# Softmax division moved from the probabilities to the outputs in two of four attentions

## What was changed

In the four-head attentions the exponentials are no longer normalised. The unused 16 columns beside each head's values are ones in place of zeros, so that the matmul with the values leaves the sums of the exponentials in the output rows beside the values. Once per batch a matmul with a 0/1 matrix spreads those sums over the 128 rows into the bank M, ScalarE makes exp(-ln(sum)) of them in two operations, GpSimd multiplies `o_s` by this factor, and the projection follows one step later than before. The logarithm and the exponential share a function table, which the norm ahead of each attention loads. The unrolled steps ahead of the loop grow by one and the loop makes two turns in place of three.

```diff
@@ -652,6 +652,7 @@
     c.add("centre", 128)
     c.add("selector", 16 * 128 // 2)
     c.add("ident", 128)
+    c.add("sums", 128)
     for e in (8, 16):
         c.add(f"rank{e}", e)
     for n in ("f0_gamma", "f0_beta", "a2_gamma", "a2_beta", "f3_gamma", "f3_beta"):
@@ -828,6 +829,8 @@
             top = [sb(f"m{p}", [128, NV]) for p in range(2)]
             total = [sb(f"t{p}", [128, NV]) for p in range(2)]
             inv = [sb(f"i{p}", [128, NV]) for p in range(2)]
+            late = a["proj"]
+            factor = sb("f", [128, G, TOK]) if late else None
             o_s = [sb(f"o{p}", [128, G, TOK]) for p in range(2)]
             mask = sb("mask", [128, H])
             rscale = sb("rscale", [128, 1])
@@ -851,9 +854,9 @@
                                  "o_copied", "projected", "added_in"))
 
 
-            scored, pos_added, maxed, exped, inverted, normalised, turned, turned_a, turned_v, valued = (
+            scored, pos_added, maxed, exped, inverted, normalised, turned, turned_a, turned_v, valued, summed, logged = (
                 sem(n) for n in ("scored", "pos_added", "maxed", "exped", "inverted", "normalised", "turned", "turned_a",
-                                 "turned_v", "valued"))
+                                 "turned_v", "valued", "summed", "logged"))
             if pos:
                 skew = nc.dram_tensor(f"skew{L}", (8, NH, TOK * (TOK + 1)), F32, kind="Internal").ap()
                 shifted = [sb(f"sh{p}", [128, NV, TOK]) for p in range(4)]
@@ -877,7 +880,7 @@
                 def _(pool):
                     for p in range(2):
                         for t in range(2):
-                            pool.memset(vz[p][t][:, :, :], 0.0).then_inc(set_up, 1)
+                            pool.memset(vz[p][t][:, :, :], 1.0 if late else 0.0).then_inc(set_up, 1)
                     if pos:
                         for m in range(NI):
                             pool.memset(padded[m][:, :, 0:1], 0.0).then_inc(set_up, 1)
@@ -1002,9 +1005,9 @@
 
             n_items, per_turn = 8 * NI, 2 * NI
             V_AHEAD = 3 if a["proj"] else 2
-            FIRST, START = -4, 3
+            FIRST, START = -4, 4 if a["proj"] else 3
             TURNS = (n_items - START - 5) // per_turn
-            END = n_items + (NI - 2 if a["proj"] else 0)
+            END = n_items + (NI - 1 if a["proj"] else 0)
 
             class At:
 
@@ -1063,6 +1066,12 @@
                             for v in range(masked_here, H):
                                 op = pool.tensor_scalar(qz[p][:, v, :], qs[p][:, :], mask[:, v:v + 1], None, ALU.mult)
                             op.then_inc(masked_pool, 1)
+                        if late and at.batch(2, back=2):
+                            b, p = at.batch(2, back=2)
+                            here = settle(pool, b + 1)
+                            pool.wait_ge(self.ready[0], self.ready[1])
+                            pool.wait_ge(inverted, here)
+                            pool.tensor_tensor(o_s[p][:, :, :], o_s[p][:, :, :], factor[:, :, :], ALU.mult).then_inc(normalised, 1)
 
                     step(At(None, FIRST - 1))
                     run(pool, step)
@@ -1111,7 +1120,10 @@
                         if at.item(1):
                             u, x = at.item(1)
                             n = place(x)[2]
-                            pe.wait_ge(normalised, u + 1)
+                            if late:
+                                pe.wait_ge(exped, SLACK + u + 1)
+                            else:
+                                pe.wait_ge(normalised, u + 1)
                             pe.wait_ge(turned_a, SLACK + u)
                             pe.wait_ge(turned_v, SLACK + u)
                             for t in range(2):
@@ -1127,12 +1139,9 @@
                                 mm = pe.matmul(V[0:QN[t], 128 * t:128 * t + 128], xb[p][:, QO[t]:QO[t] + QN[t]],
                                                self.w(L + "wv"), start=True, stop=True)
                             mm.then_inc(v_ready, 1)
-                        if a["proj"] and at.batch(2, back=2):
-                            b, p = at.batch(2, back=2)
-                            pe.wait_ge(o_copied, SLACK + b + 1)
-                            pe.wait_ge(added_in, SLACK + b)
-
-                            pe.wait_ge(v_placed, SLACK + (min(b + 3, 8) if at.i is None else b + 3))
+                        if late and at.batch(1, back=2):
+                            b, p = at.batch(1, back=2)
+                            pe.wait_ge(normalised, b + 1)
                             for g in range(G):
                                 mm = pe.matmul(M[:, 0:TOK], self.w(L + "wo", 128 * g, 128), o_s[p][:, g, :], start=g == 0, stop=g == G - 1)
                             mm.then_inc(projected, 1)
@@ -1152,6 +1161,14 @@
                                     mm = pe.matmul(O[TILE * v:TILE * v + TILE, g, QO[t]:QO[t] + n], vz[p][k][0:QN[k], head, :],
                                                    probT[x % 2][k][0:QN[k], v, 0:n], start=k == 0, stop=k == 1)
                             mm.then_inc(valued, 1)
+                        if late and at.batch(3, back=2):
+                            b, p = at.batch(3, back=2)
+                            pe.wait_ge(o_copied, SLACK + b + 1)
+                            pe.wait_ge(added_in, SLACK + b)
+
+                            pe.wait_ge(v_placed, SLACK + (min(b + 3, 8) if at.i is None else b + 3))
+                            pe.matmul(M[:, 0:G * TOK], self.w("sums"), o_s[p][:, :, :].rearrange("p g n -> p (g n)"), start=True,
+                                      stop=True).then_inc(summed, 1)
 
                     run(pe, step)
 
@@ -1186,7 +1203,7 @@
                                 dve.tensor_reduce(top[x % 2][0:n, :].rearrange("p (a v) -> p a v", a=nb),
                                                   s_view(x, n).rearrange("p a (v n) -> p a v n", v=NE), AX.X, ALU.max,
                                                   negate=True).then_inc(maxed, 1)
-                        if at.item(2):
+                        if not late and at.item(2):
                             u, x = at.item(2)
                             n = place(x)[2]
                             dve.wait_ge(exped, SLACK + u + 1)
@@ -1240,6 +1257,14 @@
                             act.activation(probT[x % 2][0][0:QN[0], :, 0:n],
                                            T[0:QN[0], 0, 0:NV * QW].rearrange("p (v n) -> p v n", n=QW)[:, :, 0:n],
                                            ACT.Copy).then_inc(turned_a, 1)
+                        if late and at.batch(2, back=2):
+                            b, p = at.batch(2, back=2)
+                            act.wait_ge(summed, b + 1)
+                            act.wait_ge(normalised, b)
+                            act.activation(factor[:, :, :], M[:, 0:G * TOK].rearrange("p (g n) -> p g n", g=G),
+                                           ACT.Ln).then_inc(logged, 1)
+                            act.wait_ge(logged, b + 1)
+                            act.activation(factor[:, :, :], factor[:, :, :], ACT.Exp, scale=-1.0).then_inc(inverted, 1)
                         if at.item(3):
                             u, x = at.item(3)
                             n = place(x)[2]
@@ -1247,8 +1272,11 @@
                             act.wait_ge(turned, SLACK + u - 1)
                             for v in range(NV):
                                 src = score[x % 2][0:n, v, :] if pos else S[x % 2][0:n, v // NE, (v % NE) * TOK:(v % NE) * TOK + TOK]
-                                op = act.activation(prob[x % 2][0:n, v, :], src, ACT.Exp, bias=top[x % 2][0:n, v:v + 1],
-                                                    accum_out=total[x % 2][0:n, v:v + 1])
+                                if late:
+                                    op = act.activation(prob[x % 2][0:n, v, :], src, ACT.Exp, bias=top[x % 2][0:n, v:v + 1])
+                                else:
+                                    op = act.activation(prob[x % 2][0:n, v, :], src, ACT.Exp, bias=top[x % 2][0:n, v:v + 1],
+                                                        accum_out=total[x % 2][0:n, v:v + 1])
                             op.then_inc(exped, 1)
 
                     run(act, step)
@@ -1642,6 +1670,7 @@
     diag("mean", np.full((64, 64), 1 / 64, f))
     diag("centre", np.eye(64, dtype=f) - np.full((64, 64), 1 / 64, f))
     at("ident")[:] = np.eye(128, dtype=f)
+    at("sums")[32 * (np.arange(128) // 32) + 16, np.arange(128)] = 1
     ones = np.zeros((128, 16, 128), np.uint16)
     for s in range(3):
         for h in range(2):
```

## The program it belongs to

```python
# L0 (L2 is alike, with a relative position score added before the softmax)
attn = jnp.einsum('bhnd,bhmd->bhnm', q, k) * SCALE
attn = jax.nn.softmax(attn, axis=-1)
out = jnp.einsum('bhnm,bhmd->bhnd', attn, v)
out = out.transpose(0, 2, 1, 3).reshape(B, N, C)
return jnp.einsum('bnc,oc->bno', out, W_proj) + b_proj
```

## Where the time went without the edit

| | us |
|---|---|
| median of 3 runs | 2928.83 (2925.82 to 2935.7) |
| the profiled execution | 2943.42, of it span 2940.9 |
| busy over the span | PE 2456.2, DVE 2438.4, ACT 1516.5, POOL 1924.3 |
| first-layer attention, main loop | about 2040 to 2164 of the span |
| third-layer attention, main loop | about 2448 to 2590 of the span |

### Its profile

How to read it: one execution, slowest core, us unless ns; L and a number is a source line. 1 busy time by engine, 2 the same in 40 slices (tenths; PEclk the granted TensorE clock), 3 DMA queues, 4 the chain that set the end, 5 groups by cost and what they waited for, 6 DMA issues and landing times. The chain is left out here.

```text
span 2940.9 us, 37752 instructions
## 1 busy us (share of the span) xinstructions
PE 2456.2 (84%) x12089; PEld 882.5 (30%) x12089; DVE 2438.4 (83%) x2557; ACT 1516.5 (52%) x3014; POOL 1924.3 (65%) x1455
## 2 busy tenths in 40 slices
PE   6888888888888888888888888877888886889898
PEld 2222222222222222222222222213653434542432
DVE  4999999999999999999999988896745556832555
ACT  4444544544444454555555455544655644555565
POOL 4999999999999999999999988895100001000000
PEclk8999999999999999999999989898878998789999
DMA  4223232323232323233332313422000024200000
GB/s 157 92 87 104 76 109 71 108 74 106 78 103 76 105 74 105 82 117 101 87 107 75 100 53 95 107 69 86 1 1 1 1 62 123 61 1 1 1 1 11
DMA packets 100446, 210.94 MB, mean 72 GB/s; under 512 B 15088, under 2 KB 45808, under 8 KB 99632
## 3 DMA queue, kind: packets, MB, share of 16 engines
q1 hardware_dynamic: 100272, 208.82, 24.2%
HBM read 176.34 MB, written 32.42 MB: 71 GB/s over the span
## 5 line engine op out<-in xcount | busy, mean ns | idle before, releaser
L602 POOL TENSOR_TENSOR ssm_weighed<-ssm_state,ssm_c_rep 128x750 f32<-128x750 f32 (+2 forms) x960 | 1361.2, 1434 | 107.8 <-DVE ssm_state L561 101.6
L509 ACT ACTIVATE work<-work,a_neg 128x750 f32<-128x750 f32 (+3 forms) x960 | 784.2, 817 | 718.9 <-PE work L316 712.3
L316 PE MATMUL work<-ssm_stack,ssm_weights 96*128 96x512 bf16 (+3 forms) x2867 | 731.5, 337 | 325.5 <-DVE ssm_state L561 302.9
L561 DVE TENSOR_TENSOR_SCAN ssm_state<-work,ssm_dbx 128x750 f32<-128x750 f32 (+2 forms) x576 | 904.4, 1596 | 19.9 <-ACT work L511 13.8
L366 PE MATMUL ysum<-ssm_weighed,ssm_weights 128*64 128x375 f32 (+1 forms) x3584 | 809.3, 531 | 0.0
L561 DVE TENSOR_TENSOR_SCAN ssm_state<-work,ssm_pool_dbx 128x750 f32<-128x750 f32 (+2 forms) x384 | 616.4, 1605 | 11.5 <-ACT work L511 9.5
L592 POOL TENSOR_TENSOR ssm_pool_dbx<-ssm_rows_in,ssm_b_rep 128x750 f32<-128x750 f32 (+2 forms) x384 | 547.6, 1426 | 38.0 <-DMA ssm_rows_in<-dx_rows 38.0
L544 DVE TENSOR_TENSOR ssm_dbx<-work,ssm_b_rep 128x750 f32<-128x750 f32 (+2 forms) x576 | 497.5, 864 | 39.8 <-PE work L316 39.4
L316 PEld LDWEIGHTS work<-ssm_stack,ssm_weights 96*128 96x128 bf16 x2867 | 185.4, 99 | 1101.9 <-DVE ssm_state L561 689.1
L366 PEld LDWEIGHTS ysum<-ssm_weighed,ssm_weights 128*64 128x64 f32 x3584 | 182.1, 138 | 286.8 <-issue 256.9
L461 ACT ACTIVATE ssm_part<-ysum 128x375 bf16<-128x375 f32 (+1 forms) x140 | 67.6, 484 | 123.9 <-PE ysum L310 123.9
(11 more groups left out here) (439 smaller groups left out, 2661.1 us busy)
## 6 DMA issues: line engine op xcount, KB each, us to landing
ssm_rows_in<-dx_rows SPq DMA_DIRECT2D x614, 187.5 KB, 3.3
split<-ssm_part SPq DMA_DIRECT2D x60, 281.2 KB, 4.1
ssm_stack<-split SPq DMA_DIRECT2D x30, 562.5 KB, 6.9
ssm_rows_in<-dx_rows SPq DMA_DIRECT2D x52, 187.0 KB, 3.3
ssm_rows_in<-dx_rows SPq DMA_DIRECT2D x102, 93.5 KB, 2.7
skewL<-atL2pad SPq DMA_DIRECT2D x16, 282.0 KB, 3.6
dx_rows<-ssm_delta_x SPq DMA_DIRECT2D x12, 375.0 KB, 2.5
atL2sh<-skewL SPq DMA_DIRECT2D x16, 280.5 KB, 3.1
```

Source lines behind the costliest of these rows:

```text
L316: mm = pe.matmul(work[:, start + a:start + b], selector[:, 128 * (k % 16):128 * (k % 16) + 128], stack[gr.i % 2][k // 16][:, 2 * h + t, a: ...
L509: op = act.activation(later, later, ACT.Exp, scale=a_neg[:, PAIRS * gr.layer + k:PAIRS * gr.layer + k + 1])
L561: dve.tensor_tensor_scan(state[u % RING][:, 0:gr.width], work[:, at:at + gr.width], source[:, 0:gr.width], 0.0, ALU.mult, ALU.add).then_in ...
L602: pool.tensor_tensor(weighed[u % PAST][:, 0:gr.width], state[u % RING][:, 0:gr.width], repeated(c_rep, gr, h), ALU.mult).then_inc(weighed_ ...
```

## Forecast, written ahead of the run

VectorE was taken as tightest in the third layer (85%), with TensorE setting the pace after the change. Gains of 8 us and 21 to 26 us, less 6 us at layer ends, net about 27 us: 2900 us, range 2880 to 2922.

## Timing with the edit

The edit saved 0.55% of the run time.

| | before | after |
|---|---|---|
| median | 2928.83 us | 2916.93 us (2908.65 to 2919.58, 5 runs) |
| ratio, 95% interval | | 0.9945 [0.9926, 0.9965] |
| span of the profiled execution | 2940.9 us | 2906.9 us |
| first-layer attention, from its memset to that of the experts | 138.5 us | 124.0 us |
| third-layer attention, from its first copy of `xn` to the memset of the experts | 154.5 us | 141.2 us |

The change makes the kernel faster: by 12 us (0.4%) between the medians, by 0.55% in the ratio above.

The account below looks back on a forecast made before the run.

Parts of the forecast that it names:

- the sum: Four-head attentions: 32 items x 0.26 us in the first layer, 32 x 0.66 to 0.8 us in the third, less 6 us.
- VectorE falls by 1.1 us per item, TensorE then sets the pace: Steady four-head batches: VectorE falls to 1.7 and 2.5 us per item; TensorE sets 3.2 us (first layer), 3.6 us (third).
- denser work may raise it: Third-layer attention: the granted clock, only 0.80, may rise with denser TensorE work; the gain per item is 0.66 to 0.8 us.
- The link that was taken out ahead of the transposes: Way to the transposes: one link of exponential, reciprocal, multiplication, transposition goes; no separate size given.
- ScalarE's accumulator reads: Four-head attentions: the reads go as well; nothing was counted for them.
- TensorE gets 0.21 us per item, 0.85 us per batch: Four-head batches: one added 128x374 float32 matmul costs TensorE 0.85 us per batch, 0.21 us per item.
- At the end of each layer some 3 us: Last batch of each layer: sum, logarithm, exponential and product in series, some 3 us with handovers; 6 us go back.
- The way to a slower kernel: Shared PSUM bank holds TensorE up at handovers: 3 us in each of 16 batches, 48 us, about 2950 us; slower 0.06.

## Review

### Why the prediction was right in direction and range, and half wrong in size

**Main cause.** The normalisation on VectorE was a heavy load on the batches of the two four-head attentions: taken out with nothing in its place it brings 61 us (2929.52 to 2868.57 us, outputs not divided). The work that replaces it costs 48 us of that (2868.57 to 2916.93 us), and 12 us between the medians of before and after are left. The forecast was a gain of 8 us in the first layer and of 21 to 26 us in the third, less 6 us at their ends, net about 27 us (the terms give 23 to 28): 2900 us in a range of 2880 to 2922. Faster was right and the range holds 2916.93; the gain was less than half of the forecast. That the time fell into the range is partly luck. Before its own costs the sum held 43 to 48 us of relief (gains of 29 to 34 us, and the 14 us of added TensorE work that they are net of), against 61 measured; its costs were 20 us (0.85 us in each of 16 batches and 6 us at the ends), against 48. The two errors work against each other.

**"VectorE falls by 1.1 us per item, TensorE then sets the pace": right in the first layer, with the floor mis-sized.** VectorE's busy time per batch fell by 4.1 us in both layers (11.1 to 7.0, 14.5 to 10.4), 1.0 us per item. But the floor was taken from TensorE's busy time at the clock it then had, 2.97 us per item at a granted 0.88 and 3.36 at 0.80. Without the added work TensorE is busy for 10.23 and 10.28 us per batch, 2.56 us per item, at 1.00, and the batches take 10.5 and 12.4 us, down from 13.8 and 17.05. In the first layer TensorE does set the pace there; in the third, where VectorE is busy for 10.4 us too, neither does alone. So the relief was worth 61 us as a whole, 13 to 18 us more than the sum held. The batch lengths that the forecast came to, 12.8 and 14.4 us, are near those measured after (12.3 to 12.4 us; 14.2 us, or 15.6 us at 0.89), but only because the floor was too high by about as much as the added work was priced too low.

**What of the relief is the clock.** The prediction said only that denser work may raise it. In the kernel before, TensorE waited about 1.6 us in each steady first-layer batch for VectorE to normalise first and copy the transposes afterwards, and then ran scores in 1.56 us that take 0.88 us at the higher clock. With one idle matmul of 0.9 us put into that gap (two in the third layer) and nothing else changed, batches went from 13.8 to 12.2 us and from 17.0 to 15.7 us at a clock of 1.00, and the kernel from 2929.52 to 2915.4 us: about the same gain as the change, with VectorE's work all in place. It is the clock that did it: in a run of the kernel before with another loop shape, a batch with the wait of 1.64 us in full stayed at 1.00 and took 12.15 us as well. At equal clock the change gains nothing in the first layer (12.15 or 12.2 us before, 12.3 to 12.4 us after) and 1.5 us per batch in the third (15.7 against 14.2).

**What of it is VectorE's work.** With reciprocal and multiplication put back on VectorE, on data that waits for nothing and into a tile that nobody reads, the changed kernel's first-layer batches took 14.0 us in place of 12.3 at a clock of 1.00, and the whole 2956.95 us. That 1.65 us is, within 0.1, what separates the kernel before with its gap filled (12.2) from the changed one without its added work (10.5). So in the first layer the work on an in-order engine accounts for the whole relief at equal clock, as far as two differences from two kernels can be compared. The link that was taken out ahead of the transposes was not put back alone; that it added nothing is inferred. ScalarE's accumulator reads added nothing: with them alone put back the batches stayed at 12.3 and 14.2 us at a clock of 1.00 (2915.35 us). In the third layer the clock fell to 0.74 in that run, so work and link are not told apart there.

**"TensorE gets 0.21 us per item, 0.85 us per batch": the step that failed.** The operations took about what was forecast (0.90, 0.47, 0.52 and 0.97 us), but a batch grew by 1.85 us in the first layer and 1.75 us in the third (10.5 to 12.35, 12.4 to 14.2), twice the term. TensorE is busy 1.13 us longer, and it waits for the rest: in the first layer for GpSimd's product (0.55 us) and for the addition behind the projection (0.25 us), in the third for the bank M. With the matmul of the sums alone the batches took 11.56 and 14.17 us: in the third layer that matmul and its wait of 0.83 us for VectorE's copy of the values are the whole price, in the first layer factor and product add 0.8 us. Over 16 batches this is about 29 us, where 14 us were counted.

**"At the end of each layer some 3 us": too small.** From the last batch's masks to the experts' memset the changed kernel takes 38.0 and 41.0 us, without the added work 27.4 and 33.8 us. That is 10.6 and 7.1 us, of which the two batches in that stretch explain 3.7 and 3.5 us; 6.9 and 3.6 us are the ends, 10.5 us for both layers where 6 were counted. Even that is low, as the run without the added work had a clock of 0.80 in the third layer's end. With the matmul of the sums kept and only the factor and the product left out, the stretch took 29.5 and 31.35 us at 0.99 and 1.00, so these two alone cost 8.5 and 9.6 us there, most of the 28 us between that kernel (2888.53 us) and the changed one. Two batches, not one, pass through factor and product in series: TensorE waits 2.14 and 2.23 us for the products, the clock of the stretch goes to 0.91 and 0.83, and the eight matmul records of the norm behind take 5.3 and 5.1 us in place of 2.8.

**The way to a slower kernel** was the bank M holding TensorE up, at 3 us per batch, 48 us in all. The added work costs 1.8 us per batch, matmul included, and its waits alone 0.7 to 0.8 us; only the third layer's 0.83 us is a wait for the bank itself. That the whole price came to 48 us as well is chance: about 29 us of it are batches, and the ends are the largest part of the rest. The kernel did not become slower because the relief, 61 us, was larger.

**Loop shape.** Fewer loop turns, made alone in the kernel before, gave 2926.28 us, ratio 0.9997 [0.9974, 1.002]: no part of it.

**Open.** The shares of clock and VectorE's work don't add up to a split of the 12 us, since a shorter batch also moves the waits that the clock depends on: third-layer batches after go back and forth between 14.2 us at 1.00 and 15.6 us at 0.89, and the same waits, 1.04 us for the transposes and 0.83 us for the values, stand in batches of both kinds. In the profiles 35 of the 48 us that the added work costs are found in the two attentions (18.4 and 16.8); 8 us lie in stages that nothing touched, and 5 us are how far the profiled executions are from their medians. And the two attentions together take 265.1 us in the profile after and 285.7 us in that of the kernel before with the new loop shape, 20.5 us apart. The profiled execution after is 8 us faster than the median of its kernel; in which stage the others lose that is not shown.

### What to carry to other kernels

Before TensorE's busy time is taken as a floor, look at the granted clock of the stretch: at 0.80 to 0.88 the floor is not one, and a short wait in every batch may be what holds it there; filling the wait is a cheap trial. Price added work on an in-order engine by the handovers of the buffer that it needs, not by its duration alone: a 0.9 us matmul in a bank that four users share cost 1.05 to 1.75 us per batch, and a serial chain at the end of a stage is paid by every batch that has not yet closed, 8.5 and 9.6 us per layer here with the clock that its waits cost. When VectorE is relieved, check what the replacement waits for; here 61 us were freed and 48 spent.

### What the runs showed of the hardware that was not expected

More work made a kernel faster: 21 idle matmuls of 128x374 (0.76 to 0.90 us each) took 14 us off the whole, and the granted clock of the steady batches was 1.00 where it had been 0.88 and 0.80. With a wait of 0.73 to 0.82 us in each steady first-layer batch the clock stayed at 1.00 in all of them; in the kernel before, with either loop shape, waits of 1.53 to 1.64 us went with 0.78 to 0.88 in all batches but one. The wait's length is not the whole of it: that one, with 1.64 us in full, stayed at 1.00 (12.15 us), and third-layer batches after, with waits of 1.04 us for the transposes and 0.83 us for the values, came out at 1.00 and at 0.89. Whole executions go with it: of the runs of the kernel before, one took 2924.07 us at a mean granted clock of 0.949 and one 2946.94 us at 0.933, with the same program.

ScalarE's accumulator reads show as 0.2 us each in the rows, but one begins before the exponential ahead of it has ended (at 2514.94 us of the trace of before, against an end at 2515.03), and four per item changed no batch.
